# One list of attention tiles, and 16 of the expert tiles run inside the attention

**Profiler page.** The page is one execution under the profiler, slowest core; times in us unless marked ns, Lnnn a source line. Parts: engine busy times, 40 slices in busy tenths (PEclk is TensorE's granted clock), DMA queues, the critical chain, the costliest instruction groups (busy, mean ns, idle before and its releaser), DMA issues. The chain is left out here.

```text
span 1169.9 us, 22836 instructions
## 1 busy us (share of the span) xinstructions
PE 957.3 (82%) x7500; PEld 313.4 (27%) x7500; DVE 366.8 (31%) x1309; ACT 1029.2 (88%) x883; POOL 78.3 (7%) x103
## 2 busy tenths in 40 slices
PE   4478887898788888888988888888888888856896
PEld 3432221222122212121211121111211121126795
DVE  6953510354033503350320023002300230037574
ACT  1279898989989899989999989998999999955685
POOL 1000000010001000100010001000000000003343
PEclk9789999999989999999999999998999999988898
DMA  3023000000000000000200000000000001002321
GB/s 84 13 75 77 6 16 13 7 23 6 15 11 24 5 16 15 24 5 16 87 23 6 6 17 23 6 5 17 10 19 5 20 5 51 1 1 57 104 82 40
DMA packets 39988, 30.30 MB, mean 26 GB/s; under 512 B 13625, under 2 KB 36158, under 8 KB 39888
## 3 DMA queue, kind: packets, MB, share of 16 engines
q1 hardware_dynamic: 35632, 22.31, 7.3%
q0 software_dynamic: 2816, 6.33, 1.6%
q10 hardware_dynamic: 1440, 0.28, 0.1%
HBM read 19.02 MB, written 10.40 MB: 25 GB/s over the span
## 5 line engine op out<-in xcount | busy, mean ns | idle before, releaser
L605 ACT ACTIVATE ring<-psum 128x1536 f32<-128x1536 f32 (+1 forms) x704 | 926.1, 1558 | 38.9 <-PE psum L1278 35.3
L1291 PE MATMUL psum<-ring,vw 128*32 128x512 f32 x4096 | 555.7, 611 | 1.9 <-issue 1.7
L1278 PE MATMUL psum<-qm,kw 32*128 32x512 f16 x2048 | 276.4, 388 | 135.4 <-ACT ring L605 120.2
L1278 PEld LDWEIGHTS psum<-qm,kw 32*128 32x128 f16 x2048 | 68.0, 91 | 594.6 <-ACT ring L605 542.7
L923 DVE SCALAR_TENSOR_TENSOR ft<-psum,own_rows,ft 128x512 f32<-128x512 f32 x24 | 18.0, 750 | 420.2 <-PE psum L1291 420.2
L1291 PEld LDWEIGHTS psum<-ring,vw 128*32 128x32 f32 x4096 | 81.2, 108 | 124.4 <-issue 121.1
L520 POOL COPY rows<-tok_i 128x4 int32 (+1 forms) x8 | 2.7, 342 | 920.4 <-DVE slot_i L992 920.4
L1371 PE MATMUL psum<-ring 128*128 128x128 f32 x328 | 50.9, 302 | 9.6 <-DVE ring L1082 8.7
L513 POOL DMA_INDIRECT out_dram<-fo,fr x40 | 39.5, 987 | 148.9 <-DVE fo L1095 148.3
L1371 PEld LDWEIGHTS psum<-ring 128*128 128x128 f32 x328 | 43.3, 206 | 16.5 <-DVE ring L1082 15.1
L643 ACT ACTIVATE ring<-ring 128x512 f32<-128x512 f32 x40 | 25.2, 630 | 24.1 <-DVE ring L1074 23.4
(11 more groups left out here) (190 smaller groups left out, 545.4 us busy)
## 6 DMA issues: line engine op xcount, KB each, us to landing
fr<-slot_rows SPq DMA_DIRECT2D x42, 129.0 KB, 2.1
qm<-q_split SPq DMA_DIRECT2D x256, 16.0 KB, 1.7
xres<-in_L_attn_x_dram SPq DMA_DIRECT2D x8, 256.0 KB, 6.3
q_split<-qt SPq DMA_DIRECT2D x8, 256.0 KB, 2.2
gt<-q_gates SPq DMA_DIRECT2D x128, 16.0 KB
experts<-in_L_ffn_w_dram SPq DMA_DIRECT2D x8, 256.0 KB, 3.2
kw<-in_L_ffn_w_dram SPq DMA_DIRECT2D x8, 256.0 KB, 4.3
slot_rows<-pad_rows SPq DMA_DIRECT2D x9, 129.0 KB
```

What stands on the lines that cost most here:

```text
L605: act.activation(ring[:, r0:r0 + n, :], psum[:, b0:b0 + n, :], ACT.Sigmoid, scale=SHARP / SPLIT ** 2, bias=-SHARP * THRESHOLD).then_inc(si ...
L1278: last = pe.matmul(psum[:, u % BUFS * UNIT + i, :], kw[rows_j, at:at + P], qm[rows_j, g, :], start=True, stop=True, tile_position=(QR * j, 0))
L1291: last = pe.matmul(acc[QR * j:QR * (j + 1), :], vw[:, at:at + QR], ring[:, slot_of[tile], :], start=(kb == 0), stop=(kb == KB - 1), tile_p ...
```

**Timings so far.**

| what | value |
|---|---|
| median of 3 runs | 1174.25 us (1170.03 to 1174.77) |
| the profiled execution | 1171.71 us, span 1169.9 us |
| TensorE busy | 957.3 us (82%) |
| ScalarE busy | 1029.2 us (88%) |
| VectorE busy | 366.8 us (31%) |
| GpSimd busy | 78.3 us (7%) |
| first sigmoid of scores starts | 71.4 us |
| last sigmoid of scores starts | 1035.1 us |
| mean granted TensorE clock | 0.962 of full speed |

**Task.**

```python
def layer(x):                                   # x: (2, 2048, 128) float32
    x = x + attn(layernorm(x))
    return x + ffn(layernorm(x))

def attn(x):                                    # 16 heads of 8
    x_norm = layernorm(x) * gamma + beta
    q, k = heads(x_norm @ w_q), heads(x_norm @ w_k)
    v = heads(x @ w_v)
    q, k = l2_normalize(q), l2_normalize(k)
    align = einsum('bhqd,bhkd->bhqk', q, k)     # 2048 x 2048 for each of 2 x 16 heads
    resonance = 0.5 + 0.5 * tanh((align - 0.27) * 15)
    gate_q = 0.25 + 0.75 * sigmoid(q . g_q)
    gate_k = 0.25 + 0.75 * sigmoid(k . g_k)
    fused = einsum('bhqk,bhkd->bhqd', resonance * gate_q[..., :, None] * gate_k[..., None, :], v)
    return merge(fused) @ w_o + b_o

def ffn(x):                                     # 4096 tokens, 8 experts, 128 -> 512 -> 128
    prob = softmax(x @ switch_w + switch_b)
    e = argmax(prob)                            # one expert for each token
    return (gelu_tanh(x @ w1[e] + b1[e]) @ w2[e] + b2[e]) * max(prob)
```

**Modification.**

- The 2048 attention tiles are one list, cut into 683 units of three across the borders of chunks. Chunk 0 takes its tiles by blocks of 512 keys.
- The prologue makes only chunk 0. Chunks 1 to 3 are made inside the attention of chunk 0, chunks 4 to 7 inside that of chunks 1 to 4. Queries and gates stay in SBUF.
- Each job of TensorE, and each extra operation of ScalarE, has a unit of its own in a list. VectorE's order is written out.
- Expert tiles 0 to 15 run inside the attention of chunks 5, 6 and 7 (6, 5 and 5 of them). Their GELU is h * sigmoid(1.5957691 h (1 + 0.044715 h^2)), with squares and products on VectorE and one sigmoid on ScalarE. GpSimd copies their weights, and those of tiles 16 to 19.
- The padding rows are stored before the last chunk is scattered, five tiles of them for each expert.
- There are 39 expert tiles, not 40; 23 remain in the tail.

The core of the diff:

```diff
-ROUTES_AT = 16
-GATES_AT = 54
-AHEAD = 2
+RING = UNIT * SLOTS_U
+
+
+POST_AT = {"wo": 0, "lnt": 2, "logits": 3, "rank": 5}
+ROUTES_AFTER = 3
+FIRST_AT = ({"x1t": 1, "qk0": 3, "qk1": 4, "gdot": 8, "k0": 17, "k1": 18, "v": 19, "gt": 22, "q0": 23, "q1": 24},
+            {"x1t": 20, "qk0": 25, "qk1": 28, "gdot": 32, "k0": 38, "k1": 39, "v": 40, "gt": 44, "q0": 45, "q1": 46},
+            {"x1t": 42, "qk0": 48, "qk1": 49, "gdot": 52, "k0": 59, "k1": 60, "v": 62, "gt": 64, "q0": 66, "q1": 68})
+FIRST_GATES_AT = (17, 38, 60)
+LATER_AT = {"x1t": 4, "qk0": 6, "qk1": 7, "gdot": 8, "k0": 11, "k1": 12, "v": 13, "gt": 14, "q0": 15, "q1": 16}
+GATES_AFTER = 12
+EXPERT_AT = ((5, (9, 11, 13, 15, 17, 19)), (6, (6, 8, 12, 14, 17)), (7, (6, 10, 12, 14, 16)))
+SIGMOID_AFTER = 9
+EARLY_TILES = 13
+GELU_SLOPE = 1.5957691216057308
+GELU_CUBIC = 0.044715
...
-    at = [sum(sizes[:u]) for u in range(n)]
-    return list(zip(at, sizes))
+Q_SLOTS = 5
...
+def tile_order(chunks, per_batch, groups, key_blocks):
+
+    order = []
+    for s in range(chunks):
+        spans = [range(key_blocks)]
+        if s == 0:
+            spans = [range(kc * TPC, (kc + 1) * TPC) for kc in range(per_batch)]
+        elif s == per_batch:
+            spans = [range(key_blocks - TPC), range(key_blocks - TPC, key_blocks)]
+        order += [(s, g, kb, j) for span in spans for g in range(groups) for kb in span for j in range(HG)]
+    return order
...
+    def unit_at(s, offset):
+        return s * CHUNK_TILES // UNIT + offset
+
...
+    for c in range(1, QC):
+        at_unit.update({(kind, c): u for kind, u in FIRST_AT[c - 1].items()})
+    for c in range(QC, NCH):
+        for kind, i in LATER_AT.items():
+            at_unit[kind, c] = quad_at(c - QC + 1, i)
+    for c in range(NCH - 1):
+        for kind, i in POST_AT.items():
+            at_unit[kind, c] = quad_at(c + 1, i)
+    expert_units = [quad_at(s, i) for s, quads in EXPERT_AT for i in quads]
+    for tile, u in enumerate(expert_units):
+        at_unit["turn", tile] = u
+        at_unit["up", tile] = u + 4
+    for tile in (IN_LOOP, IN_LOOP + 1):
+        at_unit["turn", tile] = expert_units[-1] + 8 * (tile - IN_LOOP + 1)
+    for i, kind in enumerate(POST_AT):
+        at_unit[kind, NCH - 1] = UNITS + i
+    misc_order = sorted(at_unit, key=lambda job: at_unit[job])
+    misc_no = {job: i for i, job in enumerate(misc_order)}
 
     x_tok = x.rearrange("b t d -> (b t) d")
...
+            def fetch(x):
+                r = x % ROWS_BUFS
+                if x >= ROWS_BUFS:
+                    sp.wait_ge(out_stored[r], x // ROWS_BUFS * 16)
+                slot = sp.value_load(first_slot[0:1, x:x + 1], min_val=0, max_val=NO_ROWS)
                 sp.dma_start(fr[:, r, :], slot_rows[bass.ds(slot, P), :]).then_inc(rows_loaded[r], 16)
...
-            sp.wait_ge(rows_free, NCH + 1)
-            for x in range(FULL):
-                if x >= ROWS_BUFS:
...
-
             sp.wait_ge(sched_ready, 1)
...
-                for r in range(ROWS_BUFS):
-                    wait(out_stored[r], rnd * 16)
-                    fetch(rnd * ROWS_BUFS, r)
-            for r in range(AHEAD):
-                wait(out_stored[r], NT // ROWS_BUFS * 16)
-                fetch(NT, r)
+                pad = sp.value_load(pad_slot[0:1, e:e + 1], min_val=0, max_val=NO_ROWS - PADS * P)
+                sp.dma_start(slot_rows[bass.ds(pad, PADS * P), :].rearrange("(n p) w -> p n w", p=P),
+                             pad_rows[:].unsqueeze(1).to_broadcast([P, PADS, RW])).then_inc(pads_stored, 16)
+            sp.wait_ge(rows_free, NCH - 1)
+            for x in range(EARLY_TILES, FULL):
...
+            def stage_early(x):
+                if x >= WORK_BUFS:
+                    pool.wait_ge(fo_ready, x + 1)
+                r = x % WORK_BUFS
+                e = pool.value_load(eid[0:1, x:x + 1], min_val=0, max_val=E - 1)
+                pool.tensor_copy(fw1[:, r, :], w1_all[:, bass.ds(e * F, F)])
+                pool.tensor_copy(stage[:, r, :], experts[:, bass.ds(e * EW, EW)]).then_inc(staged, 1)
+
+            def result(x):
+                pool.wait_ge(fo_ready, x + 1 + WORK_BUFS)
+                scatter(x)
...
+            for s, units in EXPERT_AT:
+                rows_at = 0
+                for u in units:
+                    if rows_at == 0 and u > POST_AT["rank"]:
+                        store_rows(s - 1)
+                        finish_rows(s - 1)
+                        rows_at = 1
+                        if s == QC + 1:
+                            pool.wait_ge(sched_ready, 1)
+                            pool.wait_ge(experts_loaded, 16 * E * (FC + 3))
+                            pool.wait_ge(misc_free, misc_no["q1", NCH - 1] + 1)
+                            stage_early(0)
+                            stage_early(1)
+                    if x == EARLY_TILES - 2:
+                        pool.wait_ge(sched_ready, 2)
+                    if x > 0:
+                        result(x - 1)
+                    stage_early(x + 2)
+                    x += 1
+            result(IN_LOOP - 1)
+            for x in range(IN_LOOP + 2, STAGED_EARLY):
+                stage_early(x)
+
+            pool.wait_ge(pads_stored, 16 * (E + 1))
+            store_rows(NCH - 1)
+            for x in range(IN_LOOP, NT):
...
+            def resonate(u):
+                t0 = u * UNIT
+                n = min(UNIT, len(tiles) - t0)
+                act.wait_ge(scores_ready, u + 1)
+                if u >= SLOTS_U:
+
+                    act.wait_ge(pv_done, (t0 - (SLOTS_U - 1) * UNIT - 1) // HG + 1)
+                r0, b0 = u % SLOTS_U * UNIT, u % BUFS * UNIT
+                act.activation(ring[:, r0:r0 + n, :], psum[:, b0:b0 + n, :], ACT.Sigmoid,
                                scale=SHARP / SPLIT ** 2, bias=-SHARP * THRESHOLD).then_inc(sig_done, 1)
 
...
-                with act.Fori(b * QC, (b + 1) * QC) as s:
-                    units(s, 0, ROUTES_AT)
-
-                    act.wait_ge(d_ready, s + 1)
...
+            def loop_activation(x):
+
+                act.wait_ge(loop_hidden, x + 1)
+                act.activation(fg[:, x % 2, :], fg[:, x % 2, :], ACT.Sigmoid,
+                               scale=GELU_SLOPE * GELU_CUBIC).then_inc(loop_sigmoid, 1)
+
+            gates_at = {u: c + 1 for c, u in enumerate(FIRST_GATES_AT)}
+            gates_at.update({at_unit["gdot", c] + GATES_AFTER: c for c in range(QC, NCH)})
+            routes_at = {at_unit["logits", c] + ROUTES_AFTER: c for c in range(NCH - 1)}
+            sigmoid_at = {u + SIGMOID_AFTER: x for x, u in enumerate(expert_units)}
+            for u in range(UNITS):
+                if u in routes_at:
+                    route_sigmoids(routes_at[u])
+                if u in gates_at:
+                    open_gates(gates_at[u])
+                if u in sigmoid_at:
...
-                    dve.tensor_scalar(ft[:], acc, own_rows[:, 0:1], None, ALU.mult).then_inc(acc_free, 1)
+
+            def full(kind, c):
+                dve.wait_ge(misc_full, misc_no[kind, c] + 1)
+
...
+            def take_block(i):
+
+                s, g = tiles[heads[i] * HG][:2]
+                dve.wait_ge(pv_done, ends[i])
+                if i == chunk_blocks[s][0]:
+                    dve.tensor_scalar(ft[:], acc, own_rows[:, g:g + 1], None, ALU.mult).then_inc(acc_free, 1)
                 else:
                     dve.scalar_tensor_tensor(ft[:], acc, own_rows[:, g:g + 1], ft[:], ALU.mult,
...
+            def loop_turn(x):
+
+                r4 = (x - 2) % WORK_BUFS
+                full("turn", x)
+                if x < IN_LOOP:
+                    last = dve.tensor_copy(ftt[:, x % 2, :], misc[:, 0:P])
+                if x > 1:
+                    if x - 2 >= WORK_BUFS:
+                        dve.wait_ge(out_stored[(x - 2 - WORK_BUFS) % ROWS_BUFS],
+                                    (x - 2 - WORK_BUFS) // ROWS_BUFS * 16 + 16)
+                    last = dve.tensor_tensor(fo[:, r4, :], misc[:, P:P + D], fb2[:, r4, :], ALU.add)
+                last.then_inc(misc_free, 1)
...
+            def finish_row(x):
+                r, r4 = x % ROWS_BUFS, x % WORK_BUFS
                 dve.scalar_tensor_tensor(fo[:, r4, :], fo[:, r4, :], fr[:, r, PROB:TOKEN], fr[:, r, D:2 * D],
                                          ALU.mult, ALU.add).then_inc(fo_ready, 1)
 
-
...
+            def loop_up(x):
+
+                h, u = fh[:, x % 2, :], fg[:, x % 2, :]
+                full("up", x)
+                dve.tensor_tensor(h.rearrange("p (c n) -> p c n", c=FC), misc.rearrange("p (c n) -> p c n", c=FC),
+                                  fb1[:, x % WORK_BUFS, :].unsqueeze(2).to_broadcast([P, FC, P]),
+                                  ALU.add).then_inc(misc_free, 1)
+                dve.wait_ge(misc_free, misc_no["up", x] + 1)
+                link(dve.tensor_tensor(u, h, h, ALU.mult))
```

(256 more changed lines are left out.)

1225 lines of the change are left out of this document (540 added, 685 removed).

**After the run.** Run time went down by 7.4%.

The changed kernel takes 1086.91 us (median of 4 runs, 1086.09 to 1090.07) against 1174.51 us for the kernel before in the same comparison: ratio 0.926, 95% interval 0.922 to 0.930.

A forecast was written before the change was run, and what follows sets the result against it. The prediction took ScalarE's score sigmoids to bound the attention, with TensorE close behind. It summed 44 us before the attention, 990 us of attention and 86 us after it to 1120 us, range 1095 to 1142.

The forecast's parts named there:

- the attention 25 us longer: Attention: net of fewer units, expert sigmoids, late scores and extra preparations in the first chunk, plus 25 us, to 990 us.
- Front: Before the first scores: only one chunk prepared instead of four, so attention starts near 44 instead of 71.4 us, minus 27.
- Tail: After the attention: 17 fewer expert tiles save 36 us, a 17.5 us gap shrinks to 6; 133 falls to 86 us.
- Expert tiles in the attention: Sixteen expert tiles moved into the attention: sixteen sigmoids add 10 us on ScalarE, TensorE jobs delaying scores add 17 us.
- every job makes the score banks late; 34 jobs at about half a microsecond: In the attention, in-order TensorE delays scores at each of 34 expert-tile jobs, giving 17 us.
- 21 units fewer: In the attention, fewer sigmoid units save only overhead, since the elements stay: about 8 us.
- Chunk 0: First attention chunk hosts three preparations instead of one, each 4.5 us of TensorE, with a longer VectorE chain: 6 us.

**Why the prediction was right in its direction and 33 us too high.**

The main cause of the 85.6 us between the two spans (1169.9 and 1084.3 us) is this: work in front of and behind the attention went away or moved under it. 44.4 us come from the tail and 32.4 us from the front; the attention itself, into which all that work went, became 8.8 us shorter (954.9 against 963.7 us from the first to the last sigmoid's start). The prediction had the attention 25 us longer, 990 us where 954.9 us were measured, and that term is the miss; the front was forecast 5 us too long and the tail 4 us too short, which nearly cancel.

- **Front, forecast -27 us, measured -32.4 us.** The forecast let the preparation of three of the four chunks leave the front, and that was right: one chunk is prepared instead of four, and the first sigmoid starts at 39.0 instead of 71.4 us.
- **Tail, forecast -47 us, measured -44.4 us.** The forecast took sixteen tiles and the empty fortieth off, and most of a gap before the padded tiles. Putting the sixteen tiles back in the tail lengthened it by 32.7 us (2.04 us a tile; the forecast took 2.13 us from the pitch of the chain). The other 11.7 us (134.8 - 123.1) belong to the rest of what changed in the tail, the padding rows stored early and the empty fortieth tile above all, where the forecast had 13 us; no run took these apart. No stretch like the 17.5 us between the last full tile's result and the first padded tile is left: the longest wait of TensorE in the last 64 us of the span is 3.3 us.
- **Expert tiles in the attention, forecast +27 us (10 us of sigmoids and 17 us of jobs that make the scores late), measured +6.9 us.** Without them, all expert tiles in the tail, chunks 5 to 7 took 344.6 instead of 351.5 us. The step that failed is "every job makes the score banks late; 34 jobs at about half a microsecond". The scores are made in units of three tiles and multiplied with the values in groups of four, so three units in four are followed by a value group of 1.07 us and one is not; the 1.16 us up-projection stands in the free one, and ScalarE waited 0.2 us for scores in 800 us of attention. With all jobs of chunks 1 to 7 moved one unit later, onto a value group, the kernel took 1114.83 us, 28 us more, 15.3 us of it in chunks 5 to 7. What stays is the sigmoid in ScalarE's queue: two score sigmoids with it between them start 1.85 instead of 1.33 us apart. Sixteen times 0.52 us is 8.3 us, which is enough for all of the 6.9 us.
- **What the old attention lost, not in the sum at all.** The forecast took the 965 us of before as the base and added to it. But ScalarE starts a sigmoid of three tiles every 1.33 us when nothing holds it up, which makes 113.6 us for a chunk and 909 us for eight: of the other 55 us of the old attention 3 us were ScalarE's small sigmoids, for routes and gates, and the rest were stops. Some 20 us went at the four places where TensorE's loop over chunks branches back; it stood there 2.28 to 2.97 us, and the granted clock was 0.57 to 0.81 over 8 to 10 us around or behind the stop. The kernel before with nothing but its loops written out took 1149.65 us, 22 us less than its base of 1171.79 us, and its chunks 1 to 7 were 22.4 us shorter. This is the largest single term that the sum lacked, and the profile's page hid it: ScalarE was busy for 925 of the 964 us of attention, 96%, which reads as a full engine. Much of what was left stood in the chunks that also prepare another one: with the loops written out, chunks 1 to 3 took 119.9 us each and chunks 4 to 7, without a preparation, 115 us.
- **Placement of the other jobs, also missing.** Chunks 1 to 7 of the new kernel are 14.6 us shorter than the unrolled old kernel's after the experts' 6.9 us are taken off (819.3 - 811.6 + 6.9). All of it is in chunks 1 to 3 (345.0 against 359.7 us), which prepare another chunk in both kernels; chunk 4, which does so only in the new one, takes 115.1 us in both. The 14.6 us is what is left over, and no run took it apart: besides the jobs' places, queries and gates no longer go through DRAM. That places matter is shown: all jobs one unit later cost 28 us, and the second of three pairs of jobs in each of four chunks moved next to the first cost 7 us, most of it where TensorE then waited 1.69 us for VectorE's copy and the clock fell. These moved jobs left the free unit as well as their distance, so what distance alone is worth was not tested.
- **21 units fewer, forecast -8 us, by the starts under 1 us.** A chunk is 85.3 units at 1.33 us in the new list, and 80 at 1.33 with 8 at 0.90 us in the old one: 113.5 and 113.6 us. The forecast had no row for the overhead that it let each unit save.
- **Chunk 0, forecast +6 us, measured +21.2 us.** The forecast took TensorE's 4.5 us for a preparation, and a longer chain on VectorE, as the price. The trace shows two things more. VectorE takes the accumulating bank out 16 times instead of 4, in order behind the preparations' steps, and value groups wait 9.5 us for it; and the jobs of chunk 0 don't keep to the free units. Leaving some 17 us of VectorE's work out shortened the chunk by 5.1 us only. That chunk is still 17 us longer than the unrolled old kernel's (138.1 against 121.3 us). How these divide between the jobs' places, the bank's 16 releases and a granted clock of 0.90 to 0.93 in four of its seven stretches of some 20 us stays open.

Together: -23 for loops in all of the attention, +7 for experts, -15 for placement and +22 for chunk 0 (143.2 against 121.3 us in the unrolled kernel) are -9 us. They add up because placement is what the other three leave.

Of branches the Trainium skill, "Runtime: NRT & Kernel Launch", section "Instruction fetch mechanics", says that a taken branch to code outside the window of instructions that are held makes the sequencer fetch it before it can go on. This case agrees in what it can show: the idle of 2.28 to 2.97 us, put down to nothing the profile names, stands at each of TensorE's four back-edges and is gone without them. That a fetch fills it is not shown.

**What to carry to other kernels.**

Before adding a cost to a stage, find that stage's floor from the differences between the starts of its bounding instruction, since here the busy time of overlapping instructions reached 96% while a twentieth of the stage was stops. Where two groupings beat against each other (three tiles to a unit, four to a value group), find the step at which the second engine has nothing due, and put side work of that length there: the sixteen expert tiles cost 7 us in that slot, and all jobs of seven chunks one step later cost 28 us. Price a loop's back-edge on TensorE in the middle of a saturated stage at the 4 to 6 us it cost here before choosing it over written-out code.

**What was not expected of the hardware.**

- A back-edge of a loop over some 120 us of attention costs more than its stop: 2.28 to 2.97 us idle on TensorE, then some microseconds at the lower clock level (0.57 to 0.81 of full speed over 8 to 10 us), in all 4.3 to 5.9 us of the chunk. With jobs moved together, a wait of 1.69 us for VectorE had the clock at 0.72 over the next 6 us at two of three places, and at full speed at the third.
- The sigmoid of 1536 elements from PSUM keeps a pace of 1.33 us while the profile shows 1.60 us (before) and 1.66 us (after) for one on average, and 926 to 929 us of busy time where the pace gives 909 us.
- A 512-element sigmoid slipped between two of 1536 costs 0.52 us of pace, though it is shown with 0.63 us when it stands alone.
